# Closing norms split in an attention of eight pairs, and the first steps of the stage behind it made inside that attention

## Chip, cores, metric

One core of a Trainium2 chip runs the whole program, one launch. The metric is the device time in microseconds (us). Its engines, as the profile names them: PE is TensorE (PEld its weight loads), DVE is VectorE, ACT is ScalarE, POOL is GpSimd, SP is SyncE, which starts the DMAs. Each engine works through its own list of instructions in order; they wait for each other by semaphores.

## The reference, cut to what matters

Four layers of gated cross attention and feed forward run on x of 2 x 1024 rows by 256. The change lies in layer 1: its attention ("l1x") and the feed forward behind it ("l1f").

```python
def _L1_xattn_ref(x, latents, mask, g_x, b_x, g_l, b_l, Wq, Wkv, Wout, g_o, b_o):   # 16 heads of 64
    xn, ln = layer_norm(x, g_x, b_x), layer_norm(latents, g_l, b_l)
    q = jnp.einsum('bnd,de->bne', ln, Wq)
    kv = jnp.einsum('bnd,de->bne', jnp.concatenate([xn, ln], axis=1), Wkv)
    ...
    attn = jax.nn.softmax(sim, axis=-1)
    out = jnp.einsum('bhij,bhjd->bhid', attn, v)
    ...
    out = jnp.einsum('bne,ed->bnd', out, Wout)
    return layer_norm(out, g_o, b_o)

def _L1_ffn_ref(x, w1, conv_w, conv_b, w2):
    # bit_linear: act_quant(x) is round(x * 127 / max|x| of the row), weight_quant(w) is
    # clip(round(w / mean|w|), -1, 1), that is ternary weights
    h = bit_linear(x, w1)
    h = depthwise_conv1d(h.transpose(0, 2, 1), conv_w, conv_b).transpose(0, 2, 1)
    return bit_linear(jax.nn.silu(h), w2)

x = x + jnp.tanh(g_xattn[1]) * _L1_xattn_ref(ctx_1024, _layernorm(x), ...)
x = x + jnp.tanh(g_ffn[1]) * _L1_ffn_ref(_layernorm(x), ...)
```

## The kernel before

The stages follow each other; at the end of each, `end_stage` clears the semaphores and lets all engines meet. x stays in SBUF as 16 tiles of 128 rows; four tiles (512 rows) are a chunk n = 0 to 3, and chunks 0 and 1 are batch 0.

**The attention, `cross64` (lines 1420 to 2117), with its order written by `plan64` and `thirds` (1215 to 1270).** Two heads are a pair; 8 pairs by 2 batches are 16 phases `at` = 0 to 15, each in two halves h of 512 queries. A half computes nine score tiles, in three groups: scores, exponentials on ScalarE (L1892), their sum by additions on GpSimd (L1617, L1621), values (L1760). Beside that run the "ring" passes (L1701) and VectorE's maxima (L1989) for the next phase, and in h = 0 the next pair's projections q, k (L1659), c and v (L1682). After the last group of a half comes the output projection "wo" (L1777) of the half before, which VectorE adds to `acc` (L2036, L2038). All of these, other than ring, values and sums, take one of two PSUM slots in turn ("jobs"): job m waits until the slot of job m - 2 is emptied. Every engine walks through the same list of events, and takes those that concern it, so an event's place in the list is its place on each engine.

The norm of chunks 2 and 3 ("norm") stands in phase 0 after the second group of scores: VectorE's statistics (L1953, L1956), GpSimd's variance to the power -0.5 and the shift "lean" (L1556 to L1552), ScalarE's scaling (L1814), all at that one place. The closing norm ("close") of batch 0's two chunks follows the output projection of its last pair, at the ends of halves (7,1) and (8,0): VectorE (L2053, L2056), GpSimd (L1578 to L1552), ScalarE (L1877), GpSimd's scale and addition into x (L1586, L1589). Batch 1's two closings are the stage's tail.

**The feed forward, `ffn1` (2638 to 3090), with `plan1` (2601).** Sixteen groups g (8 blocks of 128 hidden channels by 2 batches): widening matmuls `up` (L2789), VectorE's multiplication with the row's step size (L3017), the convolution as matmuls with diagonal "taps" (`mix`, L2802; two taps and VectorE's third at L3026, or all three on TensorE), SiLU on ScalarE (L2918). `side` says what stands beside which group. Ahead of group 0: both weights and the conv table are loaded (L2715 to L2717), chunks 0 and 1 are normed and quantised (L2965 to L2986), turned (L2764, copied out by ScalarE L2898) and their step sizes turned (L2774, L2904), the first weight's mean is formed (L2990, L2756, L2994), it is made ternary (L3001, L3003, L2908), and GpSimd makes 24 taps (L2744).

## Time and profile before

| | |
|---|---|
| median of 3 runs | 3222.03 us (3221.69 to 3223.55) |
| profiled execution | 3218.73 us, span 3217.0 us |
| mean granted TensorE clock | 0.966 of full speed |
| busy shares of the span | PE 90%, PEld 50%, DVE 50%, ACT 40%, POOL 40% |
| l1x, first to last instruction | 316.1 to 1342.5 us |
| l1f, first to last instruction | 1343.65 to 1482.1 us |

Times in rows are microseconds from the span's start. The share of busy time is a mean over stages; what a change in one stage does is read from that stage's stretch of the trace. "<-" behind an idle time names the instruction whose end released the waiting engine. A matmul of 32-bit data shows as two in the rows.

### The profile page before, as it was taken

How to read it: one execution, taken by the hardware profiler on the slowest of the kernel's cores; microseconds unless marked ns; L12 is line 12 of the kernel's file. 1: busy time of each engine (PE TensorE's matmuls, PEld its weight loads, DVE VectorE, ACT ScalarE, POOL GpSimd, SP SyncE). 2: the span in 40 equal slices, each digit the busy share in tenths (PEclk: the TensorE clock that was granted, in tenths of full speed). 3: DMA queues.
4: the chain of work that ended last, by engine and by line, in shares of the span. 5: the costliest groups of instructions: out<-in, count | busy, mean ns of one | idle time of the engine just before them, and what ended most of it. 6: DMA issues, size and time to landing. Idle time of an engine off the chain costs nothing. (4 is left out here: it accounts for less than half of the span.)

```text
span 3217.0 us, 41894 instructions
## 1 busy us (share of the span) xinstructions
PE 2910.2 (90%) x16085; PEld 1600.9 (50%) x16101; DVE 1620.9 (50%) x3314; ACT 1275.7 (40%) x1809; POOL 1284.9 (40%) x1025
## 2 busy tenths in 40 slices
PE   7999899999999999697988999968887899988798
PEld 3576444444444444244467889843333233322687
DVE  3635564554555555585651222156553787785400
ACT  4442444344344444364521111124333466555232
POOL 2241366665666666701244222215555210000443
PEclk9999999999999999898999999989998899999899
DMA  1410000000000000000025556420001000000476
GB/s 55 109 35 11 28 6 6 11 6 6 6 11 6 6 6 1 27 1 29 1 91 217 195 181 223 178 79 6 7 7 37 9 11 8 11 11 1 143 231 176
DMA packets 76857, 175.74 MB, mean 55 GB/s; under 512 B 19549, under 2 KB 54290, under 8 KB 63860
## 3 DMA queue, kind: packets, MB, share of 16 engines
q0 software_dynamic: 21744, 118.63, 10.8%
q1 hardware_dynamic: 54916, 54.43, 5.6%
q8 instruction: 130, 2.13, 0.3%
q14 instruction: 67, 0.55, 0.1%
HBM read 141.70 MB, written 27.64 MB: 53 GB/s over the span
## 5 line engine op out<-in xcount | busy, mean ns | idle before, releaser
L1621 POOL TENSOR_TENSOR l1x_added<-l1x_added,l1x_probs 128x1024 f32<-128x1024 f32 x224 | 526.9, 2352 | 182.2 <-ACT l1x_probs L1892 158.4
L1892 ACT ACTIVATE l1x_probs<-l1x_slots 128x1024 f32<-128x1024 f32 x256 | 261.5, 1023 | 316.4 <-PE l1x_slots L1745 315.4
L1158 DVE TENSOR_REDUCE l3a_halves<-l3a_ring 128x1 f32<-128x512 f32 x512 | 323.8, 683 | 87.9 <-PE l3a_ring L1000 84.0
L1989 DVE TENSOR_REDUCE l1x_tops<-l1x_ring 128x1 f32<-128x512 f32 x512 | 324.6, 684 | 56.1 <-PE l1x_ring L1701 55.9
L1738 PE MATMUL l1x_slots<-l1x_Q,l1x_K 64*128 64x512 f32 x1152 | 306.5, 610 | 13.3 <-ACT l1x_probs L1892 11.0
L1117 ACT ACTIVATE l3a_probs<-l3a_slots 128x1024 f32<-128x1024 f32 x256 | 248.1, 1021 | 166.0 <-PE l3a_slots L1021 166.0
L1760 PE MATMUL l1x_pv<-l1x_probs,l1x_V 128*64 128x512 f32 x1152 | 268.1, 599 | 0.0
L3628 DVE TENSOR_TENSOR l2f_hh<-l2f_sg,l2f_hid 128x256 f32<-128x256 f32 (+1 forms) x184 | 69.8, 380 | 217.2 <-ACT l2f_sg L3475 217.2
L952 POOL TENSOR_TENSOR l3a_OT<-l3a_raw,l3a_rsum 128x512 f32<-128x512 f32 x16 | 20.2, 1265 | 394.2 <-DVE l3a_rsum L1189 394.2
L3475 ACT ACTIVATE l2f_sg<-l2f_hid 128x256 f32<-128x256 f32 (+1 forms) x184 | 64.5, 351 | 280.6 <-PE l2f_hid L3391 278.3
L3391 PE MATMUL l2f_hid<-l2f_xgT,l2f_gate 128*128 128x256 f32 (+1 forms) x736 | 166.9, 349 | 2.3 <-ACT l2f_xgT L3462 1.5
L1621 POOL TENSOR_TENSOR l3x_added<-l3x_added,l3x_probs 128x1024 f32<-128x1024 f32 x56 | 134.6, 2404 | 80.9 <-ACT l3x_probs L1892 61.4
L1021 PE MATMUL l3a_slots<-l3a_lifted,l3a_K 32*128 32x512 f32 x1024 | 151.7, 642 | 16.6 <-ACT l3a_probs L1117 15.7
L3391 PE MATMUL l2f_hid<-l2f_xgT,l2f_up 128*128 128x256 f32 (+1 forms) x736 | 166.4, 349 | 0.0
L1760 PEld LDWEIGHTS l1x_pv<-l1x_probs,l1x_V 128*64 128x64 f32 x1152 | 82.1, 137 | 160.3 <-issue 130.9
L1617 POOL TENSOR_TENSOR l1x_added<-l1x_probs 128x1024 f32<-128x1024 f32 x32 | 75.3, 2354 | 173.8 <-ACT l1x_probs L1892 173.8
L3403 PE MATMUL l2f_out<-l2f_down,l2f_hh 128*128 128x256 f32 x624 | 140.9, 379 | 0.0
L2012 DVE COPY l1x_raw<-l1x_pv 128x512 f32<-128x512 f32 x32 | 22.1, 691 | 232.0 <-PE l1x_pv L1760 232.0
L1037 PE MATMUL l3a_pv<-l3a_probs,l3a_V 128*32 128x512 f32 x1024 | 137.3, 608 | 0.0
L3391 PEld LDWEIGHTS l2f_hid<-l2f_xgT,l2f_gate 128*128 128x128 f32 x736 | 127.9, 192 | 17.0 <-ACT l2f_xgT L3462 2.3
L3391 PEld LDWEIGHTS l2f_hid<-l2f_xgT,l2f_up 128*128 128x128 f32 x736 | 127.4, 191 | 13.5
L1738 PEld LDWEIGHTS l1x_slots<-l1x_Q,l1x_K 64*128 64x128 f32 x1152 | 104.8, 190 | 54.2 <-ACT l1x_probs L1892 17.8
(709 smaller groups left out, 5314.0 us busy)
## 6 DMA issues: line engine op xcount, KB each, us to landing
l1x_w<-in_l_qkv SPq DMA_DIRECT2D x16, 384.0 KB, 3.1
slots_in<-zeros SPq DMA_DIRECT2D x1, 4992.0 KB, 18.4
l2f_yg<-rows_out SPq DMA_DIRECT2D x8, 512.0 KB, 5.6
l2f_xg<-slots_in SPq DMA_DIRECT2D x15, 272.0 KB, 3.6
slots_in<-zeros SPq DMA_DIRECT2D x1, 2944.0 KB, 19.9
x<-in_x SPq DMA_DIRECT2D x4, 512.0 KB, 7.8
l1f_w<-in_l_w SPq DMA_DIRECT2D x2, 1024.0 KB, 7.1
x<-x SPq DMA_DIRECT2D x4, 512.0 KB, 2.9
```

The costliest lines, as they stand in the source:

```text
L1021: last = nc.tensor.matmul(slots[:, j, :], K[g % 2][rows, i * P:(i + 1) * P], lifted[u % 2][rows, :], start=True, stop=True, tile_position= ...
L1037: last = nc.tensor.matmul(pv[32 * j:32 * j + 32, :], V[:, b, i, col:col + 32], probs[:, n % PROBS, j // 2, j % 2 * CH:j % 2 * CH + CH], st ...
L1117: nc.scalar.activation(probs[:, n % PROBS, pair, :], s2[pair], ACT.Exp).then_inc(s["exp_done"], 1)
L1158: nc.vector.tensor_reduce(halves[:, k % 2, col:col + 1], bank_of(banks[e]), AX.X, ALU.max).then_inc(s["bank_done"], 1)
L1617: ins = nc.gpsimd.tensor_tensor(added[h][:], probs[:, (n - 1) % PROBS, :, :], probs[:, n % PROBS, :, :], ALU.add)
L1621: ins = nc.gpsimd.tensor_tensor(added[h][:], added[h][:], probs[:, n % PROBS, :, :], ALU.add)
L1738: nc.tensor.matmul(out[:, e * HALF:(e + 1) * HALF], K[i][d, kt * P:(kt + 1) * P], Q[i][d, h * HALF:(h + 1) * HALF], start=True, stop=False ...
L1760: last = nc.tensor.matmul(pv[64 * e:64 * e + 64, :], V[i][:, kt, 64 * e:64 * e + 64], probs[:, n % PROBS, e, :], start=kt == 0, stop=kt == ...
L1892: ins = nc.scalar.activation(p, s2[m % 2], ACT.Exp)
L1989: ins = nc.vector.tensor_reduce(tops[:, e * NT + t, h:h + 1], bank, AX.X, ALU.max)
L3391: last = nc.tensor.matmul(hid[:, m % HID, j, 0:cols], wb[i][weight_names[j]][:, col:col + P], xgT[i][:, k, 0:cols], start=k == 0, stop=k = ...
L3403: last = nc.tensor.matmul(out_ps[i][:, t, :], hh[:, k, t * P:(t + 1) * P], wb[i]["down"][:, k * D:(k + 1) * D], start=k == 0, stop=k == MH ...
```

## The change

In the attention, `thirds` gets a table `beside` of what stands after which group of scores; "close" becomes two events: VectorE's and GpSimd's statistics at ("close", n), ScalarE's scaling and GpSimd's additions at ("apply", n). For batch 0 these stand in phases 8 and 9. The norm of chunks 2 and 3 is split in the same way: "norm" after the first group, ScalarE's part ("xnorm") after the second.

`take_ahead` allocates, around both stages, the ternary weights, the quantised rows, step sizes and the conv table. In l1x the weights are loaded into the tile `xn` once it is free, summed (2,0), averaged, made ternary (3,0), copied (3,0) and (4,0), and the second weight likewise in (6,0) to (8,0). Chunks 0 and 1, final after phase 9, are normed, quantised, turned and copied out in phases 11 to 13. "total", "xturn" and "xstep" are jobs with a slot. `ffn1` loses all of this and begins with three blocks' taps; the rest of its taps, and the steps of chunks 2 and 3, stand in `side`.

```diff
-def thirds(phases, pairs, events, job, maxima, turn, sums, steps, close, waiting):
+def thirds(phases, pairs, events, job, maxima, turn, sums, steps, waiting, ahead):
 
     tiles = ((0, 1, 2), (3, 4, 5), (6, 7, NT))
     first_room = (((1, 1, 1, 1), (1, 1, 1, 1), (1, 1, 1, 1)), ((2, 1, 1, 1), (2, 1, 1, 1), (2, 1, 1, 1)))
     later_room = (((0, 0, 0, 0), (1, 1, 1, 1), (1, 1, 1, 1)), ((1, 1, 1, 0), (1, 1, 1, 1), (1, 1, 1, 0)))
+    end = (phases - 1, 1)
+    beside = {(0, 0, 0): [("norm", 2)], (0, 0, 1): [("xnorm", 2)], (0, 1, 0): [("norm", 3)], (0, 1, 1): [("xnorm", 3)],
+              (1, 0, 1): [("bias", 0)], (1, 1, 1): [("bias", 1)], (2, 0, 1): [("bias", 2)], (2, 1, 1): [("bias", 3)]}
+    for n in range(NC - 2):
+        beside[pairs + n, 0, 0] = [("close", n)]
+        beside[pairs + n, 1, 2] = [("apply", n)]
+    for at, *of in ahead:
+        beside.setdefault(at, []).append(tuple(of))
...
+    def others(at, h, g):
+        for kind, *of in beside.get((at, h, g), ()):
+            events.append((kind, None, *of))
...
             scores(at, h, 0)
+            others(at, h, 0)
...
             values(at, h, 0)
-            if at == 0:
-                events.append(("norm", None, 2 + h))
-            if 1 <= at <= 2:
-                events.append(("bias", None, 2 * at - 2 + h))
+            others(at, h, 1)
             scores(at, h, 2)
+            others(at, h, 2)
             values(at, h, 1)
             turn(1)
             if h == 0 and more:
                 job("v", at + 1)
             if last[0] >= 0:
                 job("wo", *last)
-                if last != (phases - 1, 0):
-                    close(*last)
             if at == 0:
                 job("xt", 2 + h)
-    end = (phases - 1, 1)
+            for kind, *of in beside.get((at, h, "jobs"), ()):
+                job(kind, *of)
     values(*end, 2)
     sums(*end)
-    close(phases - 1, 0)
+    events.append(("close", None, NC - 2))
+    events.append(("apply", None, NC - 2))
     job("wo", *end)
-    close(*end)
+    events.append(("close", None, NC - 1))
+    events.append(("apply", None, NC - 1))
...
+                if ahead is not None and at == 3:
+                    sp.dma_start(ahead.conv[:], ahead.conv_in).then_inc(s["conv_loaded"], 16)
+                    sp.wait_ge(s["proj_done"], projected["xt", NC - 1])
+                    sp.dma_start(raw_w.rearrange("p (k m) -> p k m", k=KD), ahead.w_in[0].rearrange("(k p) m -> p k m", p=P)).then_inc(s["raw_loaded"], 16)
+                if ahead is not None and at == 6:
+                    sp.wait_ge(s["ahead_kept"], 2)
+                    sp.dma_start(raw_w.rearrange("p (k m) -> p k m", m=D), ahead.w_in[1].rearrange("(k p) m -> p k m", p=P)).then_inc(s["raw_loaded"], 16)
...
+            def apply(n):
...
+            def size_ahead(n):
+                pool.wait_ge(s["xvar_ready"], n + 1)
+                step.add(pool.tensor_scalar(ahead.size[:, n, :], ahead.mv[:, n, :, 1], EPS, None, ALU.add))
+                step.wait()
+                step.add(pool.tensor_tensor(ahead.size[:, n, :], ahead.size[:, n, :], power[:, 0:CT], ALU.pow))
+                step.wait()
+                lean_out(ahead.lean[:, n, :], ahead.mv[:, n, :, 0], ahead.size[:, n, :]).then_inc(s["xsize_ready"], 1)
...
+            def total_ahead(m, i):
+                out = slot_free(pe, m)
+                pe.wait_ge(s["part_ready"], i + 1)
+                nc.tensor.matmul(out[:, 0:1], c.ones[:], ahead.part[:, i:i + 1], start=True, stop=True).then_inc(s["ahead_psum"], 1)
+
+            def turn_ahead(m, n):
+                out = slot_free(pe, m)
+                pe.wait_ge(s["xquant_ready"], CT * (n + 1))
+                for k in range(KD):
+                    for t in range(CT):
+                        last = nc.tensor.transpose(out[:, k * CH + t * P:k * CH + (t + 1) * P], xn[:, n, t, k * P:(k + 1) * P], c.ident[:])
+                last.then_inc(s["ahead_psum"], 1)
+
+            def steps_ahead(m, n):
+                out = slot_free(pe, m)
+                for t in range(CT):
+                    g = n * CT + t
+                    last = nc.tensor.transpose(out[:, t * P:(t + 1) * P], ahead.step_size[:, g:g + 1].broadcast_to([P, P]), c.ident[:])
+                last.then_inc(s["ahead_psum"], 1)
+
...
+            def weights_ahead(i, half):
+                act.wait_ge(s["ahead_round"], 2 * i + half + 1)
+                nc.scalar.activation(ahead.columns(ahead.wt[i], i, half), ahead.columns(raw_w, i, half), ACT.Identity,
+                                     bias=ahead.shift[:, 0:1]).then_inc(s["ahead_kept"], 1)
+
+            def normalise_ahead(n):
+                act.wait_ge(s["ahead_kept"], 4)
+                act.wait_ge(s["xsize_ready"], n + 1)
+                for t in range(CT):
+                    ins = nc.scalar.activation(xn[:, n, t, :], x[:, n * CT + t, :], ACT.Identity, scale=ahead.size[:, n, t:t + 1], bias=ahead.lean[:, n, t:t + 1])
+                ins.then_inc(s["xnorm_ready"], 1)
+
+            def keep_ahead(m, n):
+                act.wait_ge(s["ahead_psum"], shown["xturn", n])
+                for k in range(KD):
+                    ins = nc.scalar.activation(ahead.xq[:, k, n * CH:(n + 1) * CH], s2[m % 2][:, k * CH:(k + 1) * CH], ACT.Identity, bias=ahead.shift[:, 0:1])
+                ins.then_inc(slot_done[m % 2], 1)
+
+            def rows_ahead(m, n):
+                act.wait_ge(s["ahead_psum"], shown["xstep", n])
+                nc.scalar.activation(ahead.row[:, n * CH:(n + 1) * CH], s2[m % 2][:, 0:CH], ACT.Copy, scale=ahead.mean[:, 0:1]).then_inc(slot_done[m % 2], 1)
+
...
-                elif e[0] == "norm":
+                elif e[0] == "xnorm" or e[0] == "norm" and (e[2] < 2 or rms is not None):
...
+            def sum_ahead(i):
+                dve.wait_ge(s["raw_loaded"], 16 * (i + 1))
+                dve.wait_ge(s["conv_loaded"], 16)
+                nc.vector.tensor_reduce(ahead.part[:, i:i + 1], raw_w, AX.X, ALU.add, apply_absolute_value=True).then_inc(s["part_ready"], 1)
+
+            def mean_ahead(m, i):
+                dve.wait_ge(s["ahead_psum"], shown["total", i])
+                nc.vector.tensor_scalar(ahead.mean[:, i:i + 1], s2[m % 2][:, 0:1], 1.0 / raw_w.shape[1] / P, 1e-5, ALU.mult, ALU.max).then_inc(slot_done[m % 2], 1)
+                slot_used(dve, m)
+                ahead_step.add(nc.vector.reciprocal(ahead.unit[:, i:i + 1], ahead.mean[:, i:i + 1]))
+
+            def ternary_ahead(i, half):
+                at = ahead.columns(raw_w, i, half)
+                ahead_step.wait()
+                ahead_step.add(nc.vector.tensor_scalar(at, at, ahead.unit[:, i:i + 1], ROUND, ALU.mult, ALU.add))
+                ahead_step.wait()
+                nc.vector.tensor_scalar(at, at, ROUND - 1.0, ROUND + 1.0, ALU.max, ALU.min).then_inc(s["ahead_round"], 1)
+
+            def stats_ahead(n):
+                dve.wait_ge(out_ready[n], 1)
+                if n:
+                    dve.wait_ge(s["xvar_ready"], n)
+                for t in range(CT):
+                    step.add(nc.vector.bn_stats(stats[:, t, :], x[:, n * CT + t, :]))
+                step.wait()
+                for t in range(CT):
+                    ins = nc.vector.bn_aggr(ahead.mv[:, n, t, :], stats[:, t, :])
+                ins.then_inc(s["xvar_ready"], 1)
+
+            def quantise_ahead(n):
+                chunk, cols = xn[:, n, :, :], slice(n * CT, (n + 1) * CT)
+                dve.wait_ge(s["xnorm_ready"], n + 1)
+                if n:
+                    dve.wait_ge(s["xquant_ready"], CT * n)
+                xquant_step.add(nc.vector.tensor_reduce(ahead.top[:], chunk, AX.X, ALU.max, apply_absolute_value=True))
+                xquant_step.wait()
...
+                for t in range(CT):
+                    nc.vector.tensor_scalar(chunk[:, t, :], chunk[:, t, :], ahead.scale[:, t:t + 1], ROUND, ALU.mult, ALU.add).then_inc(s["xquant_ready"], 1)
+
...
+    a.steps = (((2, 0, 0), "wsum", 0), ((2, 0, "jobs"), "total", 0), ((3, 0, 0), "tern", 0, 0), ((3, 0, 0), "tern", 0, 1),
+               ((3, 0, 2), "wkeep", 0, 0), ((4, 0, 2), "wkeep", 0, 1),
+               ((6, 0, 0), "wsum", 1), ((6, 0, "jobs"), "total", 1), ((7, 0, 0), "tern", 1, 0), ((7, 0, 0), "tern", 1, 1),
+               ((7, 0, 2), "wkeep", 1, 0), ((8, 0, 2), "wkeep", 1, 1),
+               ((11, 0, 0), "xstats", 0), ((11, 0, 0), "xstats", 1), ((11, 0, 2), "xput", 0), ((12, 0, 2), "xput", 1),
+               ((12, 0, 0), "xquant", 0), ((13, 0, 0), "xquant", 1),
+               ((12, 0, "jobs"), "xturn", 0), ((12, 0, "jobs"), "xstep", 0), ((13, 0, "jobs"), "xturn", 1), ((13, 0, "jobs"), "xstep", 1))
+    return a
...
 def plan1(hidden):
 
     groups = 2 * hidden
-    plan = [("stats", 0), ("stats", 1), ("sum", 0), ("total", 0), ("quant", 0), ("mean", 0), ("turn", 0), ("step", 0), ("quant", 1),
-            ("weights", 0, 0), ("turn", 1), ("step", 1), ("weights", 0, 1)]
-    side = {0: [("stats", 2)], 1: [("sum", 1)], 2: [("quant", 2), ("total", 1)], 3: [("mean", 1), ("turn", 2), ("step", 2), ("stats", 3)],
-            5: [("quant", 3)], 6: [("turn", 3), ("step", 3)], 7: [("weights", 1, 0)]}
+    plan = [("taps", 0, 3)]
+    side = {0: [("stats", 2), ("taps", 3, hidden)], 2: [("norm", 2), ("stats", 3)], 3: [("quant", 2)], 4: [("turn", 2), ("step", 2), ("norm", 3)],
+            5: [("quant", 3)], 6: [("turn", 3), ("step", 3)]}
...
-            sp.dma_start(w[0][:].rearrange("p (k m) -> p k m", k=KD), io["l1_w1"].rearrange("(k p) m -> p k m", p=P)).then_inc(s["w1_loaded"], 16)
-            sp.dma_start(conv[:], io["l1_conv"]).then_inc(s["conv_loaded"], 16)
-            sp.dma_start(w[1][:].rearrange("p (k m) -> p k m", k=MH), io["l1_w2"].rearrange("(k p) m -> p k m", p=P)).then_inc(s["w2_loaded"], 16)
...
-                pool.wait_ge(s["var_ready"], n + 1)
+                pool.wait_ge(s["var_ready"], n - 1)
...
-                if n == 1:
-                    pool.wait_ge(s["conv_loaded"], 16)
-                    for m in range(MH):
-                        for j in range(3):
-                            pool.tensor_scalar(taps[:, m, j, :], c.ident[:], conv[:, m, j:j + 1], None, ALU.mult).then_inc(s["taps_ready"], 1)
+
+            def set_taps(lo, hi):
+                for m in range(lo, hi):
+                    for j in range(3):
+                        pool.tensor_scalar(taps[:, m, j, :], c.ident[:], conv[:, m, j:j + 1], None, ALU.mult).then_inc(s["taps_ready"], 1)
```

## Rows read from the trace of the kernel before

**Rows 1.** Stretches: us, then busy us of each engine, clock, DMA share, GB/s
```profile
486.30:546.36 60.06, 59.09 (x329) 26.11 (x329) 32.97 (x51) 25.03 (x28) 42.20 (x19) 1.00 0.02 7
...
1343.65:1361.10 17.45, 6.23 (x26) 5.48 (x28) 15.43 (x41) 7.52 (x13) 15.15 (x32) 0.50 0.38 122
1361.10:1411.20 50.10, 44.61 (x135) 20.47 (x137) 38.75 (x72) 30.09 (x42) 8.67 (x16) 0.98 0.00 0
```

**Rows 2.** Timeline, VectorE: start, us, line, operation, idle before; projection added
```profile
785.33 1.22 DVE L2038 TENSOR_TENSOR l1x_acc<-l1x_acc,l1x_slots 128x1024 f32<-128x1024 f32 x1 [4.16 <-PE l1x_slots L1777]
...
820.45 1.22 DVE L2038 TENSOR_TENSOR l1x_acc<-l1x_acc,l1x_slots 128x1024 f32<-128x1024 f32 x1 [6.93 <-PE l1x_slots L1777]
...
845.39 1.22 DVE L2038 TENSOR_TENSOR l1x_acc<-l1x_acc,l1x_slots 128x1024 f32<-128x1024 f32 x1 [4.15 <-PE l1x_slots L1777]
...
888.56 1.22 DVE L2038 TENSOR_TENSOR l1x_acc<-l1x_acc,l1x_slots 128x1024 f32<-128x1024 f32 x1 [6.93 <-PE l1x_slots L1777]
...
918.51 1.22 DVE L2036 COPY l1x_acc<-l1x_slots 128x1024 f32<-128x1024 f32 x1 [2.75 <-PE l1x_slots L1777]
```

**Rows 3.** Timeline, the first closing norm of batch 0
```profile
850.54 2.07 ACT L1877 ACTIVATE l1x_acc<-l1x_acc,l1x_olean,l1x_osize 128x256 f32<-128x256 f32 x4 [6.05 <-POOL l1x_olean L1552]
...
853.57 2.08 PE L1738 MATMUL l1x_slots<-l1x_Q,l1x_K 64*128 64x512 f32 x4 [5.56 <-ACT l1x_probs L1892]
...
856.01 8.30 PE L1659 MATMUL l1x_slots<-l1x_lT,l1x_w 128*128 128x512 f32 x16
```

**Rows 4.** Timeline, phase 0, the norms of chunks 2 and 3
```profile
376.98 2.07 ACT L1814 ACTIVATE l1x_xn<-x,l1x_lean,l1x_size 128x256 f32<-128x256 f32 x4 [6.96 <-POOL l1x_lean L1552]
...
380.10 2.08 PE L1738 MATMUL l1x_slots<-l1x_Q,l1x_K 64*128 64x512 f32 x4 [3.96 <-ACT l1x_probs L1892]
...
410.99 0.40 PE L1701 MATMUL l1x_ring<-l1x_Kb,l1x_Qb 64*128 64x512 bf16 x2 [1.99 <-DVE l1x_tops L1989]
411.22 1.88 PE L1738 MATMUL l1x_slots<-l1x_Q,l1x_K 64*128 64x512 f32 x4
```

**Rows 5.** Timeline, ordinary halves (7,0) and the start of (7,1)
```profile
789.06 7.13 PE L1659 MATMUL l1x_slots<-l1x_lT,l1x_w 128*128 128x512 f32 x16
...
798.97 0.69 DVE L2012 COPY l1x_raw<-l1x_pv 128x512 f32<-128x512 f32 x1 [12.42 <-PE l1x_pv L1760]
...
818.52 1.89 PE L1777 MATMUL l1x_slots<-l1x_wo,l1x_OT 128*128 128x256 f32 x8
...
818.72 1.02 ACT L1855 ACTIVATE l1x_V<-l1x_slots 128x1024 f32<-128x1024 f32 x1 [5.59 <-PE l1x_slots L1682]
...
822.33 0.39 PE L1701 MATMUL l1x_ring<-l1x_Kb,l1x_Qb 64*128 64x512 bf16 x2 [0.52 <-DVE l1x_tops L1989]
...
823.84 1.02 PE L1738 MATMUL l1x_slots<-l1x_Q,l1x_K 64*128 64x512 f32 x4
```

**Rows 6.** Timeline, the feed forward's start and its first groups
```profile
1349.63 16.09 POOL L2744 TENSOR_SCALAR l1f_taps<-ident,l1f_conv 128x128 f32<-128x128 f32 x24
...
1361.96 2.47 PE L2789 MATMUL l1f_up<-l1f_xq,l1f_w1t 128*128 128x512 bf16 x6 [0.20 <-ACT l1f_xq L2898]
...
1364.27 3.60 PE L2802 MATMUL l1f_mixed<-l1f_h,l1f_taps 128*128 128x512 f32 x8
...
1372.01 3.24 PE L2802 MATMUL l1f_mixed<-l1f_h,l1f_taps 128*128 128x512 f32 x7 [3.27 <-ACT l1f_act_out L2918]
...
1381.67 1.04 PE L2764 MATMUL l1f_misc<-ident,l1f_xn 128*128 128x128 f32 x8
...
1382.54 0.60 PE L2774 MATMUL l1f_rows<-ident,l1f_step_size 128*128 128x128 f32 x4
...
1384.34 1.25 ACT L2898 ACTIVATE l1f_xq<-l1f_misc,l1f_whole_part 128x512 bf16<-128x512 f32 x2
...
1407.83 3.60 PE L2802 MATMUL l1f_mixed<-l1f_h,l1f_taps 128*128 128x512 f32 x8
```

**Rows 7.** One tile's instructions: count, ns least/median/most, first and last start
```profile
L2003 DVE CAST l1x_W<-l1x_top x17: 184/686/2212, 349.1 to 1273.8; 128x16 bf16<-128x16 f32 x15, 128x8 bf16<-128x8 f32 x2
```

214 lines of the change are left out of this document (113 added, 101 removed).

## The prediction

> **What bounds the kernel now.** I read the table of stretches first, then the page's order of stages, then the timeline of the two stages that the change touches. TensorE is the engine to watch: in an ordinary phase of the eight-pair attention it is busy 59.09 of 60.06 us at full clock [rows 1], so there nothing but TensorE's own work counts, and any other engine's step is free until TensorE waits for it. The phases repeat to the hundredth: VectorE's add of the output projection closes each half, and the ordinary halves take 820.45 - 785.33 = 35.12 us (with the next pair's projections) and 845.39 - 820.45 = 24.94 us [rows 2]. That regularity is the measuring rod: where a half is longer, something stalls. It is longer in three places, and the change touches all three.
>
> First, the closing norms of batch 0: the next two halves take 888.56 - 845.39 = 43.17 and 918.51 - 888.56 = 29.95 us [rows 2]. Second, phase 0, where the norms of chunks 2 and 3 are made. Third, the seam to the next stage: for 17.45 us after that stage's start TensorE is busy 6.23 us, at a granted clock of 0.50, which is the lower of its two levels, 1.2 GHz, while VectorE is busy 15.43 [rows 1].
>
> **Closing norms.** Before, VectorE's statistics, GpSimd's power and ScalarE's scaling follow each other at one place in the order of all engines. ScalarE sits idle 6.05 us until GpSimd's lean is there, then scales for 2.07, and all that time the exponentials behind it wait; TensorE waits 5.56 us for an exponential and resumes at half rate: 2.08 us for four matmuls that take 1.02 elsewhere, and 8.30 for a projection pair that takes 7.13 [rows 3, 5]. After, the statistics stand in the next (at,0) half and ScalarE's part two thirds of a phase later, when its input is long there. The loss was (43.17 - 35.12) + (29.95 - 24.94) = 8.05 + 5.01 = 13.06 us. New price: four scalings of ScalarE, 2.07 us (the twin in rows 4), fall behind the last exponential of a half, where ScalarE idles about as long before it copies the turned maxima, a copy not needed at once; GpSimd, which makes two additions more, is busy 42.20 of 60.06 us in a phase [rows 1]. If that cover failed, at most 2.07 per closing comes back. I take **-13.1**, bounds -9 and -13.1.
>
> **Norms of chunks 2 and 3 in phase 0.** The same pattern: ScalarE idles 6.96 us for GpSimd, normalises for 2.07, TensorE waits 3.96 and then runs a score at half rate, 2.08 against 1.02 [rows 4, 5]. With the statistics a third earlier this goes: 3.96 + 1.06, and I estimate 0.5 for the half rate that goes on behind it: 5.5. In the second half TensorE waits 1.99 for VectorE, which is busy with the statistics, and its score takes 1.88 instead of 1.02 [rows 4, 5]: 1.99 + 0.86 = 2.85, less what the statistics cost at their new place, where VectorE is also busy. That lies between 0 and the 1.99 they cost now; I take 0.45, as VectorE has a pause there. Together **-7.9**, bounds -5 and -8.5.
>
> **What is added to the attention.** VectorE's, ScalarE's and GpSimd's new steps are put into (at,0) halves. VectorE idles 12.42 us there ahead of its copy of the raw values, ScalarE 5.59 ahead of its copy of V [rows 5]. All that VectorE did in the old seam is 15.43 us, ScalarE 7.52 [rows 1]; the second weight is as large as the first. This is spread over nine halves: no half gets more than two steps of VectorE (a sum, two ternary halves, one quantising, or two statistics) and one of ScalarE besides its copies. Each fits its pause, so I cost them at nothing; if the cover is gone, a step costs its own length. SyncE's two loads of weights (1 MB each) stand behind loads of the pair's weights that are needed a phase later: nothing.
>
> TensorE's new jobs are not covered. A job takes one of two PSUM slots, so the next score waits for whoever empties the slot two before. At the ordinary seam of halves the projection ends into VectorE's add at 820.45, lasting 1.22 [rows 2]; the first score does not wait for it, the second ring pass starts at 822.33 after a wait of 0.52 for VectorE, and the next score but one at 823.84 [rows 5]. With a "total" job in between, the first score needs the slot that the add empties at 821.67, ends at about 823.0, and the ring pass follows at 823.1: +0.75. With "xturn" and "xstep" the order is projection, eight transposes (1.04), four (0.60), and the first score needs ScalarE's copy of the turned rows (1.25) [rows 6]: transposes end at about 821.4, the copy at 822.8, the ring pass starts at 824.05: +1.7. There are two of each: 2 x 0.75 + 2 x 1.7 = **+4.9**. Bounds: VectorE's wait of 0.52 absorbed and nothing more, +2; each of the six jobs costing 1.7, +10. One more memset ahead of the stage's start is 0.1 and lies in the rounding.
>
> **The next stage.** Its start is at 1343.65 (first boundary of the seam's window [rows 1]). Before, the first mixing matmul started at 1364.27, 20.6 us later, the second group's at 1372.01 or 28.4 later [rows 6]. After, weights and rows are there. The four widening halves take 2 x 0.41 us each at the rate of 2.47 us for six after the old pause [rows 6]; VectorE spreads the first as the second runs, so mixing starts at about 3.7. GpSimd's taps must be there: 16.09 us for 24 is 0.67 each, three by 2.4 us, six by 4.4, so they are not late. The clock: rows after a pause show the lower level first, so I charge mixing 0.4 us more, bounds 0 and the 1.17 that the projection lost in rows 3. Mixing of group 0 ends at about 7.6, and group 1 starts at 8.4: 28.4 - 8.4 = 20.0 earlier. Before, group 1 also waited for ScalarE, which normalised chunk 2 and loaded a table ahead of its first SiLU; both leave that path. From group 1 to group 7 took 1407.83 - 1372.01 = 35.82 us before [rows 6]; the same matmuls remain, less a one-column total. But chunks 2 and 3 are quantised one or two groups later, and ScalarE's four scalings (2.07) delay a SiLU that mixing waits for: between 0 and 2.07, I take 1.4. From group 7 on the order is the old one, and the second weight's ternary work, hidden before, is gone. **-18.6**, bounds -14 (half rate through group 0, twice the SiLU delay) and -21.
>
> **The sum.** -13.1 - 7.9 + 4.9 - 18.6 = -34.7 us. The profiled execution takes 3218.73 us for a span of 3217.0, so it would be 3184.0; it is 3.3 us under the median 3222.03 of the runs shown, and I forecast that median: 3222.0 - 34.7 = **3187**. The bounds give 3222 - 9 - 5 + 10 - 14 = 3204 and 3222 - 13.1 - 8.5 + 2 - 21 = 3181.
>
> **Rivals.** (A) *VectorE and GpSimd hold each other up.* VectorE's small cast of the maxima takes from 0.184 to 2.212 us for 8 or 16 columns [rows 7], 2.03 us more in the worst case, with GpSimd adding beside it. The moved steps have some 26 instructions of that kind; 26 x 2.03 = 52.8 us. Four halves take them, each with 12.42 - 3.1 = 9.3 us of VectorE's pause left (3.1 is my estimate of one quantising or one pair of ternary halves, a fifth of the 15.43 in rows 1): 37.2 are hidden and 15.6 reach TensorE, so 3203. Against it: GpSimd makes only two additions in that part of a half, then idles. The Trainium skill ("SBUF — State Buffer", section "SBUF: two separate sides") says that VectorE's fast forms and GpSimd lock one port pair for a whole instruction and that the loser blocks fully. By that rule, and two additions per half, the waits would all be hidden and the sum stays; the spread of the cast agrees with such a lock. (B) *The split does not take the closing stall away*, because ScalarE still meets a step whose input is late: 13.1 come back, 3200. Against it: the input is made two thirds of a phase, some 40 us, before. (C) *Slower.* Each engine runs its list in order, so one late step blocks everything behind it. Twelve halves get new or moved steps in the attention; the old closing shows the price of one such block, 8.05 us. At 12 x 8.05 = 96.6 against gains of 39.6 the kernel would be 57 us slower, 3279; it turns slower from 3.3 us per half on. Against it: nearly every step reads what was finished at least a third of a phase before; only the six TensorE jobs sit right where TensorE's next score needs their slot. (D) *The change does nothing for the seam*, as TensorE is cold and the first groups wait for VectorE and ScalarE in any order: then the gain there is only the work taken off VectorE's 15.43 us, some 9, and the result is 3197.
>
> **How the numbers follow.** Forecast 0.68 (3181 to 3195 of its own), A 0.08, B 0.06, D 0.12, C 0.04, and 0.02 for no effect at all. What a measurement of this kernel can tell from no change is about 0.2%, 6.4 us; forecast, A, B and D are all faster by more. Faster 0.93, same 0.03, slower 0.04. The range 3180 to 3204 takes in the forecast, A, B and D.
>
> **What would show it.** In the profile after: halves of 35.1 and 24.9 us across the batch's seam, with ScalarE's closing scaling in an idle stretch (right for the closings); no wait of 3 us of TensorE in phase 0; the halves after (2,0), (6,0), (12,0), (13,0) longer by 0.75, 0.75, 1.7, 1.7, and no other half longer; first mixing matmul some 4 us after the stage's start, the eighth group's at about 45.6. A half that carries only steps of VectorE or ScalarE and is longer than ordinary makes the cover wrong; a seam that gains under 14 us makes the walk through the groups wrong.

## The result and the profile after

| | before | after |
|---|---|---|
| median | 3221.86 us, 4 runs (3212.04 to 3223.55) | 3176.74 us, 4 runs (3170.84 to 3181.93) |
| profiled execution, span | 3217.0 us | 3178.3 us |
| mean granted TensorE clock | 0.966 | 0.972 |
| busy share of PE, DVE | 90%, 50% | 91%, 51% |

The ratio of the times is 0.9864, with a 95% interval of 0.9839 to 0.9888: 45 us less, where 35 were forecast. The direction and the places are those of the forecast. The time lies under the range, whose low end was 3180: the gain was sized too low. The sections below say where, and how much of the 45 us is the sample of executions.

The table of stretches of the changed kernel: first an ordinary phase with steps for the next stage in it, then the next stage's first 17.45 and first 50.10 us (columns: stretch, length, busy us of PE, PEld, DVE, ACT, POOL, granted clock, DMA share, GB/s).

```profile
533.07:593.13 60.06, 59.09 (x330) 26.16 (x329) 37.04 (x55) 26.09 (x28) 39.23 (x17) 1.00 0.03 8
1321.12:1338.57 17.45, 17.02 (x41) 7.20 (x43) 11.20 (x27) 7.25 (x10) 17.03 (x36) 0.82 0.00 0
1321.12:1371.22 50.10, 47.98 (x140) 22.06 (x144) 35.59 (x70) 26.79 (x39) 18.75 (x39) 0.94 0.00 0
```

A phase is 60.06 us long as before, with VectorE busy 4.07 us more in it [rows 1]. In the seam TensorE is busy 17.02 of 17.45 us, against 6.23 [rows 1].

Timeline of the changed kernel across the batch's seam: VectorE adds the output projections, and ScalarE's closing scaling (start, length, engine and line, operation, idle time before it).

```profile
834.48 1.22 DVE L2134 TENSOR_TENSOR l1x_acc<-l1x_acc,l1x_slots 128x1024 f32<-128x1024 f32 x1 [4.16 <-PE l1x_slots L1817]
869.60 1.22 DVE L2134 TENSOR_TENSOR l1x_acc<-l1x_acc,l1x_slots 128x1024 f32<-128x1024 f32 x1 [6.93 <-PE l1x_slots L1817]
...
890.47 2.06 ACT L1943 ACTIVATE l1x_acc<-l1x_acc,l1x_olean,l1x_osize 128x256 f32<-128x256 f32 x4
...
894.54 1.23 DVE L2132 COPY l1x_acc<-l1x_slots 128x1024 f32<-128x1024 f32 x1 [4.15 <-PE l1x_slots L1817]
```

The halves are 35.12 and 24.94 us, where they were 43.17 and 29.95 [rows 2], and the scaling follows other work of ScalarE with no idle time, where it stood 6.05 us waiting [rows 3].

Timeline of the changed kernel in phase 0, which answers to [rows 4]:

```profile
366.99 2.06 ACT L1880 ACTIVATE l1x_xn<-x,l1x_lean,l1x_size 128x256 f32<-128x256 f32 x4
...
373.09 1.02 PE L1778 MATMUL l1x_slots<-l1x_Q,l1x_K 64*128 64x512 f32 x4
...
401.01 0.39 PE L1741 MATMUL l1x_ring<-l1x_Kb,l1x_Qb 64*128 64x512 bf16 x2 [0.79 <-DVE l1x_tops L2085]
401.23 1.02 PE L1778 MATMUL l1x_slots<-l1x_Q,l1x_K 64*128 64x512 f32 x4
```

The score that ran 2.08 us behind a wait of 3.96 now takes 1.02 and does not wait; the one of 1.88 behind 1.99 takes 1.02 behind 0.79.

Timeline of the changed kernel, the added jobs ("total" in half (2,0), "xturn" and "xstep" in (12,0)) and the first groups of the next stage:

```profile
507.90 0.28 PE L1823 MATMUL l1x_slots<-ahead_part,ones 128*128 128x1 f32 x2
...
509.38 1.13 PE L1778 MATMUL l1x_slots<-l1x_Q,l1x_K 64*128 64x512 f32 x4 [0.88 <-DVE l1x_acc L2134]
...
1109.65 1.04 PE L1830 MATMUL l1x_slots<-ident,l1x_xn 128*128 128x128 f32 x8
1110.72 1.27 ACT L1976 ACTIVATE ahead_xq<-l1x_slots,ahead_shift 128x512 bf16<-128x512 f32 x2 [1.58 <-PE l1x_slots L1830]
1111.12 0.65 PE L1837 MATMUL l1x_slots<-ident,ahead_step_size 128*128 128x128 f32 x4 [0.44 <-DVE l1x_acc L2134]
...
1112.04 1.13 PE L1778 MATMUL l1x_slots<-l1x_Q,l1x_K 64*128 64x512 f32 x4
...
1321.54 3.39 PE L2951 MATMUL l1f_up<-ahead_xq,ahead_w1t 128*128 128x512 bf16 x7 [11.04 <-PEq L88]
1324.72 4.92 PE L2964 MATMUL l1f_mixed<-l1f_h,l1f_taps 128*128 128x512 f32 x8
...
1330.34 5.32 PE L2964 MATMUL l1f_mixed<-l1f_h,l1f_taps 128*128 128x512 f32 x12
...
1365.95 3.60 PE L2964 MATMUL l1f_mixed<-l1f_h,l1f_taps 128*128 128x512 f32 x8
```

The score behind a "total" waits for VectorE's add, as the prediction had it. Behind "xturn" and "xstep" it starts just after the end of ScalarE's copy (1110.72 + 1.27 = 1111.99), the step that the prediction named there; ahead of it "xstep" waits 0.44 for the add. Mixing starts 3.60 us after the stage's start (1321.12), and its eighth group 44.83 after it.

**Where the time went, by stretches.** Ends of stretches are rows of each trace: the first ring pass of the eight-pair attention, VectorE's adds of output projections, its multiplication in the last closing (6.04 us behind the last add in every profile; F starts there), the first statistics of the following stage (l2x), the end of the span. The three profiles of the kernel before are the first one and the runs before_again and before_early; of the changed kernel the first one, after_again and after_third (below). Each column is one execution, in us.

| stretch | before, three profiles | after, three profiles | mean change |
|---|---|---|---|
| A, start to first ring pass | 337.5, 336.8, 331.7 (early matmuls) | 335.8, 335.7, 337.1 | not touched |
| B, to the first add (phase 0) | 86.1, 86.0, 85.9 | 75.7, 75.7, 75.7 | -10.3 |
| C, the two halves behind the closings | 73.1, 75.0, 75.0 | 60.1, 60.1, 60.1 | -14.3 |
| D, the four halves that got jobs | 99.8 each | 103.9 each | +4.1 |
| T, to the last output projection's add | 9.85, 8.23, 8.23 | 8.23, 8.23, 9.89 | 0 |
| F, last closing's multiplication to the stage behind the feed forward | 144.1, 147.6, 147.7 | 125.3, 125.3, 125.3 | -21.1 |
| G, from there to the end | 1733.7, 1734.8, 1731.1 | 1736.4, 1739.0, 1739.6 | not touched |

B, C, D and F are the change: -38.1 in the first pair of profiles (86.1 - 75.7 = 10.4; 13.0; 18.8; less 4.1) and -41.6 as means of three. Every other half of the attention has the same length in both kernels, to 0.02 us: 35.12 or 24.94, but for one of 36.49 behind phase 0 and two of 22.26 and 22.16 at the end. A, T and G have the same code in both kernels (before_early apart, in A), and over all profiles of this document each differs from execution to execution: G by 11 us, A by 7, T by 1.7. In these three pairs G is longer in the changed kernel every time, by 5.1 us as a mean; that the change causes it is not shown.

### The profile page after: what moved, and what is told of

Same layout as the page of the kernel before. It is cut to its first block and busy times, and to the rows that moved or that the text cites. A ratio compares the mean times of both kernels' runs of the same rounds, so it can differ in the third digit from the quotient of the medians.

```text
span 3178.3 us, 41890 instructions
## 1 busy us (share of the span) xinstructions
PE 2899.5 (91%) x16085; PEld 1596.6 (50%) x16101; DVE 1625.7 (51%) x3316; ACT 1276.5 (40%) x1810; POOL 1285.3 (40%) x1026
## 5 line engine op out<-in xcount | busy, mean ns | idle before, releaser
L3515 PEld LDWEIGHTS l2f_hid<-l2f_xgT,l2f_gate 128*128 128x128 f32 x736 | 127.7, 191 | 16.9 <-ACT l2f_xgT L3586 2.3
L3515 PEld LDWEIGHTS l2f_hid<-l2f_xgT,l2f_up 128*128 128x128 f32 x736 | 127.4, 191 | 13.5
L1000 PE MATMUL l3a_ring<-l3a_Kb,l3a_Qb 32*128 32x512 bf16 x512 | 100.9, 386 | 33.7 <-DVE l3a_halves L1158 31.3
## 6 DMA issues: line engine op xcount, KB each, us to landing
slots_in<-zeros SPq DMA_DIRECT2D x1, 4992.0 KB, 18.4
```

The lines of the kernel that those rows point to most:

```text
L1000: last = nc.tensor.matmul(bank_of(banks[e]), Qb[g % 2][rows, at:at + P], Kb[g % 2][rows, keys], start=True, stop=True, tile_position=(32 * ...
L3515: last = nc.tensor.matmul(hid[:, m % HID, j, 0:cols], wb[i][weight_names[j]][:, col:col + P], xgT[i][:, k, 0:cols], start=k == 0, stop=k = ...
```

## The experiments

Times are medians, each compared with the kernel before on the same chip: 3222.75 us (11 runs) for after_again, norms_back, closings_back and attention_only; 3218.3 (15 runs) for early, before_early, bridge and cover; 3221.85 (9 runs) for after_third, ahead_only and early_bridge.

**after_again** and **after_third**: the changed kernel, unchanged.

> The changed kernel once more. Theory 1: its terms are those of the traces (closings -13.1, norms of chunks 2 and 3 -9.1, added jobs +4.1, seam -18.9: -37 us), and what lay beyond in the first result is TensorE's rate after short pauses, which differs from one execution to the next; so the stages that the change leaves alone, the tail of the attention (9.85 us before, 8.23 after) and the start of phase 0 differ between two profiles of this kernel by 1 to 2 us each, and the median lies 35 to 42 us under the kernel before. Rival: the change itself is worth 42 to 46; the tail is 8.2 again, the phase-0 start again 1.25 us shorter than before, and the median 42 to 48 us under.

> The changed kernel once more, on the chip of the three runs beside it. Theory 1 (the sum of the four terms is -36.9 us, and the rest of the distance to the kernel before is the lower level of TensorE's clock after short pauses, which falls differently in every execution): the median lies 35 to 42 us under the kernel before; every half of the eight-pair attention is as in the first profile to 0.05 us, and the stages behind it, whose code is unchanged, differ from the first profile by up to 8 us in sum. Rival (those stages are reproducible too): they agree within 1 us.

Measured: 3182.84 us (3181.93 to 3183.93), ratio 0.9882 [0.9866, 0.9898], 39.9 under before; and 3181.07 us (3171.24 to 3186.24), ratio 0.9863 [0.984, 0.9885], 40.8 under. Both are inside the theory's 35 to 42, and their times lie in the forecast's range, near its low end; the 45 of the first comparison is the largest of the three. In after_again two of the rival's three signs came all the same: the tail is 8.23 again and phase 0 has its 75.7 again, where the theory had them move by 1 to 2 us; its median alone speaks for the theory. In after_third the tail is 9.89 us and not 8.23 (T), and G is 3.2 us longer than in the first profile: those stretches are not reproducible to 1 us, so the rival of that run falls. The four terms are reproducible: B, C, D and F agree to 0.1 us in the three profiles.

**norms_back**: statistics and scaling of chunks 2 and 3 at one place again.

```diff
-beside = {(0, 0, 0): [("norm", 2)], (0, 0, 1): [("xnorm", 2)], (0, 1, 0): [("norm", 3)], (0, 1, 1): [("xnorm", 3)],
+beside = {(0, 0, 1): [("norm", 2), ("xnorm", 2)], (0, 1, 1): [("norm", 3), ("xnorm", 3)],
```

> The changed kernel with the norms of chunks 2 and 3 back at one place in phase 0. Theory 1: phase 0 is 9.1 us longer than in the changed kernel (6.0 in its first half, 3.1 in its second), nothing else moves; the time lies 28 us under the kernel before. Rival, that the split is worth 10.4 or more: 10.4 to 12 us longer.

Measured: 3187.61 us (3181.72 to 3190.59), ratio 0.9895 [0.9879, 0.9911], 4.8 over after_again where 9.1 were expected. Its timeline has the old pattern back, PE's score and ScalarE's scaling in phase 0:

```profile
374.23 2.07 ACT L1880 ACTIVATE l1x_xn<-x,l1x_lean,l1x_size 128x256 f32<-128x256 f32 x4 [6.96 <-POOL l1x_lean L1578]
...
377.36 2.08 PE L1778 MATMUL l1x_slots<-l1x_Q,l1x_K 64*128 64x512 f32 x4 [3.96 <-ACT l1x_probs L1958]
```

Waits and lengths are those of [rows 4]. B is 85.3 us, 9.6 longer: near the theory's 9.1, and short of the rival's 10.4. That the whole is only 5.2 longer in span (3185.9 against 3180.7) comes from F (124.0, 1.4 shorter) and G (1735.6, 3.4 shorter), where nothing was edited. By the whole alone the run decides nothing, as the intervals of the two ratios overlap.

**closings_back**: each closing's two steps again behind the output projection.

```diff
-    for n in range(NC - 2):
-        beside[pairs + n, 0, 0] = [("close", n)]
-        beside[pairs + n, 1, 2] = [("apply", n)]
...
                 job("wo", *last)
+                if last[0] == pairs - 1:
+                    events.append(("close", None, last[1]))
+                    events.append(("apply", None, last[1]))
```

> The changed kernel with the closing norms of batch 0 back at one place behind their projection. Theory 1: the two halves behind take 43.2 and 30.0 us again, 13.1 us more than in the changed kernel; the time lies 24 us under the kernel before. Rival, that the stall in those halves was another one (weights, POOL): under 6 us more.

Measured: 3192.18 us (3187.21 to 3195.6), ratio 0.991 [0.9896, 0.9924], 9.3 over after_again where 13.1 were expected. The halves are 42.51 and 29.94 us, C is 12.4 longer, so the rival (under 6) falls; the tail is 9.74, 1.5 longer; G is 5.8 shorter. The same stall, in closings_back, the kernel before and before_again, in this order:

```profile
842.65 2.08 PE L1778 MATMUL l1x_slots<-l1x_Q,l1x_K 64*128 64x512 f32 x4 [5.56 <-ACT l1x_probs L1958]
...
845.09 7.64 PE L1699 MATMUL l1x_slots<-l1x_lT,l1x_w 128*128 128x512 f32 x16
```

The kernel before has the same wait of 5.56, the same 2.08, and 8.30 for the projections [rows 3]; before_again:

```profile
852.80 2.08 PE L1738 MATMUL l1x_slots<-l1x_Q,l1x_K 64*128 64x512 f32 x4 [5.56 <-ACT l1x_probs L1892]
...
855.24 8.84 PE L1659 MATMUL l1x_slots<-l1x_lT,l1x_w 128*128 128x512 f32 x16
...
896.50 2.08 PE L1738 MATMUL l1x_slots<-l1x_Q,l1x_K 64*128 64x512 f32 x4 [2.04 <-ACT l1x_probs L1892]
```

The stretches of some 9 us behind the wait show the granted clock (third number from the end), first of closings_back, then of before_again:

```profile
842.65:846.65 4.00, 4.00 (x9) 1.47 (x10) 0.00 (x0) 1.88 (x2) 3.92 (x3) 0.56 0.01 4
846.65:852.00 5.35, 5.35 (x14) 2.38 (x13) 0.00 (x0) 1.94 (x2) 4.55 (x2) 1.00 0.00 0
```

```profile
852.80:856.80 4.00, 4.00 (x8) 1.50 (x9) 0.00 (x0) 1.88 (x2) 3.92 (x3) 0.50 0.00 0
856.80:862.00 5.20, 5.20 (x11) 2.20 (x10) 0.00 (x0) 1.32 (x2) 4.53 (x2) 0.82 0.01 3
```

Wait and program are the same at this first closing; 7.64, 8.30 and 8.84, where the full rate is 7.13 [rows 5], differ by how long TensorE stays at its lower level (0.50, 1.2 GHz) behind the wait. In before_again the second closing's score also runs at it (2.08 behind 2.04); in the first profile it took 1.13 behind 1.51. So the two closings together have a price of 12.4 (closings_back) to 15.0 us (before_again).

**attention_only**: the changed attention with `plan1` and `ffn1` of the kernel before.

```diff
-            ahead = take_ahead(nc, both, io)
-            cross64(nc, c, "l1x", ..., out_ln=(io["l1_go"], io["l1_bo"]), ahead=ahead)
-            ffn1(nc, c, "l1f", 5, io, ahead)
+        cross64(nc, c, "l1x", ..., out_ln=(io["l1_go"], io["l1_bo"]))
+        ffn1(nc, c, "l1f", 5, io)
```

> The kernel before with the split norms and closings alone; the feed forward makes its weights and rows itself, the attention takes no added jobs. Theory 1: 13.1 + 9.1 = 22 us under the kernel before, every ordinary half 35.12 or 24.94 us, the feed forward 139.6 us long as before. Rival, that the gains of the seam and of the splits overlap: 26 us or more under.

Measured: 3194.01 us (3188.9 to 3197.21), ratio 0.9917 [0.9902, 0.9931], 28.7 under before. By the whole that is the rival's number, by stretches it is the theory's: B -9.2, C -13.0, F 144.1 as before, all ordinary halves, so 22.2. The profiled span is 27.7 shorter; what is left lies in A (330.1 us, 7.4 shorter), T (-1.6) and G (+3.5). A was shortened by the program's first matmuls, on TensorE, of this run and then of after_again:

```profile
17.82 0.66 PE L427 MATMUL l0x_slots<-l0x_mask_in,l0x_mask_rows 1*128 1x154 f32 x2
18.40 0.79 PE L425 MATMUL l0x_slots<-l0x_cT,l0x_wk 128*128 128x154 f32 x4
```

```profile
17.81 0.88 PE L427 MATMUL l0x_slots<-l0x_mask_in,l0x_mask_rows 1*128 1x154 f32 x2
18.62 1.40 PE L425 MATMUL l0x_slots<-l0x_cT,l0x_wk 128*128 128x154 f32 x4
...
22.89 1.40 PE L425 MATMUL l0x_slots<-l0x_cT,l0x_wk 128*128 128x154 f32 x4
```

The same work at the same moment: a group takes 0.79 us in the one execution from 18.4 us on, and still 1.40 in the other at 22.9. The granted clock stands at 1.00 in both tables of stretches there, so the lower rate is read from the lengths of the matmuls alone. By the first ring pass it makes 5.6 us. The run cover (below) rises as early (0.79 from 18.6 us on) and has an A of 330.5.

**early** and **before_early**: the changed kernel and the kernel before, with TensorE kept busy before its first real matmul.

```diff
+            if name == "l0x":
+                for _ in range(12):
+                    nc.tensor.matmul(pv[:, 0:256], c.ident[:], c.zeros[:, 0:256], start=True, stop=True)
```

> The changed kernel, with twelve 256-column matmuls of TensorE put ahead of its first real one, while it waits for the first norm (output unused). Theory 1 (executions of one kernel differ mostly by when TensorE's clock rises in the first 30 us of the program, so the time missed my range for a reason that has nothing to do with the change): the first matmuls run at the full level, the stretch up to the first full-rate row is some 6 us shorter than in the profiles of the changed kernel, the median falls by 5 to 8 us under the repeat, to about 3176, and the executions lie within 4 us of each other. Rival (the spread comes from anywhere in the program): at most 2 us, and the same spread.

> The kernel before, with the same twelve matmuls ahead of its first real one. Theory 1: the beginning of both kernels is then alike, this one is 5 to 8 us under the kernel before, and the run labelled early is 36 to 38 us under this one (13.1 closings + 9.1 phase 0 + 18.9 next stage - 4.1 added jobs = 37.0, with up to 1.6 for the last output projection). Rival (part of the 40 to 45 us measured was the beginning of the program, by luck): under 34.

Measured: early 3170.38 us (3163.47 to 3175.78), ratio 0.9848 [0.9831, 0.9865]; before_early 3210.76 us (3207.34 to 3216.39), ratio 0.9978 [0.9967, 0.9989], 7.5 under before. Both begin at the full rate (0.79 for such a group from 16.9 us on), and at 31 us early is 7.1 ahead of after_again; but before the first ring pass 3.3 of these are lost again (A 331.9 against 335.7), and the executions still lie 12 us apart. So the beginning is one source of the spread and not the main one: of the theory only the sign and size of the gain hold, and the rival is right about the spread. Between the two, 40.4 us, more than the 36 to 38 expected: B -10.2, C -15.0, D +4.1, F -22.4, in sum -43.4, with T +1.6, G -1.9 and A +0.2. The rival (under 34) falls.

**bridge**: busy matmuls across the seam to the next stage.

```diff
                 out = slot_free(pe, m)
+                if final:
+                    for _ in range(9):
+                        nc.tensor.matmul(out[:, 0:CH], ones_b[:], W[:, 0:8, :]..., start=True, stop=True)
                 pe.wait_ge(s["ring_done"], ring_of[at, h] + 1)
...
                 last.then_inc(s["wo_psum"], 1)
+                if final:
+                    keep_busy(38)
```

> The changed kernel, with nine busy matmuls in front of the last output projection's wait for VectorE (into the slot that it then overwrites) and 38 behind it, which carry TensorE to the start of the next stage. Theory 1 (the first widening and mixing groups run at the lower level because of the pause of 11.04 us before them): the seven widening matmuls take 1.8 in place of 3.39, the first mixing group 3.6 in place of 4.92, and the next stage is about 2.3 us shorter (bounds 1 and 3). Rival (that stretch waits for VectorE and GpSimd, not for the rate): under 0.7, the first mixing matmul still starts 3.6 us after the stage.

Measured: 3171.62 us (3171.01 to 3172.61), ratio 0.9854 [0.9839, 0.9869]. The timeline of TensorE at the seam:

```profile
1310.62 8.37 PE L1670 MATMUL l1x_pv<-l1x_W,l1x_ones_b 128*128 128x512 bf16 x38
1321.46 1.02 PE L2957 MATMUL l1f_up<-ahead_xq,ahead_w1t 128*128 128x512 bf16 x4 [2.47 <-PEq L88]
...
1323.96 3.60 PE L2970 MATMUL l1f_mixed<-l1f_h,l1f_taps 128*128 128x512 f32 x8
```

The granted clock of the first 3.5 us, and of the next 5:

```profile
1321.46:1325.00 3.54, 3.11 (x11) 1.27 (x12) 2.80 (x9) 1.24 (x1) 3.54 (x13) 1.00 0.01 2
1325.00:1330.00 5.00, 5.00 (x15) 2.13 (x15) 4.06 (x9) 2.27 (x3) 4.66 (x10) 1.00 0.00 0
```

In the changed kernel the first 17.45 us had 0.82. Here the first group is at the full level, mixing starts 2.50 us behind the first widening matmul where it started 3.18 behind it, and F is 123.5 against 125.3: 1.8 of the 2.3 expected. Not all of this is shown to be the bridge's: in norms_back and ahead_only, which have no bridge and wait the same 11.05 us, the first mixing group takes 3.60 too, and F is 124.0 and 123.8. The median moved by more, because G is 1728.7 us, 8 to 11 shorter than in the three profiles of the changed kernel.

**cover**: work that nobody needs beside the ordinary halves, to find where the pauses end.

```diff
+    for at, n in ((4, 3), (5, 5), (10, 6), (14, 7)):
+        beside.setdefault((at, 0, 0), []).extend([("fill", 0)] * n)
+    beside.setdefault((1, 0, 2), []).extend([("scale", n) for n in range(9)])
...
+                    nc.vector.tensor_reduce(ahead.filled[:, ...], x[:, 8:16, :]..., AX.X, ALU.add)
...
+                    nc.scalar.activation(ahead.scaled[:, e[2], :], x[:, 8:12, :]..., ACT.Copy)
```

> The changed kernel with work that nobody needs in ordinary halves: VectorE sums of 2048 columns (2.28 us each) at the place of the moved steps, three in half (4,0), five in (5,0), six in (10,0), seven in (14,0), and nine ScalarE copies of 1024 columns (1.14 us each) ahead of the copy of V in (1,0). Theory 1 (a moved step is free until the engine's pause is used up: 12.42 us for VectorE, some 9 for ScalarE): halves (4,0) and (5,0) stay at 35.12; (10,0) is 1.3 longer and (14,0) 3.5; (1,0) 1.5 to 2.5. Rival A (VectorE and GpSimd hold each other up): already (4,0) and (5,0) are longer, by 2 us or more, and VectorE's sums stretch beyond 2.28.

Measured: 3180.77 us (3178.05 to 3186.32), ratio 0.9887 [0.9871, 0.9903]. Halves (4,0) 35.13, (5,0) 35.12, (10,0) 35.12, (14,0) 37.10; the half behind ScalarE's nine copies 26.41, 1.46 longer, at the low end of the 1.5 to 2.5 expected. The sums, and the half with seven of them:

```profile
L2227 DVE TENSOR_REDUCE ahead_filled<-x x21: 2277/2278/2281, 592.2 to 1209.5; 128x1 f32<-128x2048 f32 x21
```

```profile
1196.36 15.44 DVE L2227 TENSOR_REDUCE ahead_filled<-x 128x1 f32<-128x2048 f32 x7
...
1213.05 0.39 PE L1744 MATMUL l1x_ring<-l1x_Kb,l1x_Qb 64*128 64x512 bf16 x2 [1.80 <-DVE l1x_tops L2090]
```

No sum is stretched, and up to six are free, where the theory let six cost 1.3. Seven take 15.44 us and cost 1.97, not 3.5, so the cover is 13.5 us, 1.1 more than the pause of 12.42 [rows 5]; slack of the ring passes behind would account for that, but is not shown. So rival A's signs are absent here; but sums are not the kind of step that GpSimd's additions hold up (the rivals below), so this run measures how long the cover is and not whether VectorE is held up. The change puts 4.07 us more of VectorE into the phase shown above (37.04 against 32.97 [rows 1]), so the steps in that phase were far from the end of their cover, and no half with steps of VectorE or ScalarE alone is longer.

**ahead_only**: the changed kernel with the two diffs of norms_back and closings_back together.

> The changed kernel with the closing norms and the norms of chunks 2 and 3 back at their old places: only the next stage's weights and rows are made in the attention. Theory 1 (the four terms add up): closing halves of 42.5 to 43.7 and 29.9 to 31.3 us, four halves longer by 0.58, 0.58, 1.49, 1.49, the next stage 120.8 us long; in sum 22.2 us slower than after_third (13.1 + 9.1), 14.8 faster than the kernel before. Rival (the ahead steps and the old closings meet on an engine and cost together): more than 26 slower than after_third, with halves other than these longer.

Measured: 3198.94 us (3198.09 to 3206.25), ratio 0.9938 [0.9922, 0.9954], 22.9 under before and 17.9 over after_third. B is 85.8, C 73.0, the four halves are as in the changed kernel, F 123.8, and no other half is longer. Against after_third the parts make 10.2 + 13.0 - 1.5 = 21.7, near the 22.2 expected; the whole is less, as G is 1731.0 this time, 8.6 shorter. The rival's extra cost (over 26, other halves longer) is not there.

**before_again**: the kernel before, a second profile, nothing edited.

> The kernel before, profiled a second time. Theory 1: ordinary halves of 35.12 and 24.94 to 0.02 us; the closing halves, the tail and the unchanged stages differ from the first profile by 0.5 to 3 us each, by whether TensorE runs at the lower level behind a pause. Rival: all within 0.3 us.

Measured: one time, 3222.91 us, span 3221.2. Ordinary halves as before; C 75.03 against 73.12, T 8.23 against 9.85, F 147.6 against 144.1, which is more than the 3 us that the theory allowed. For the rest the theory holds, and with it the reading of [rows 2] as one sample of a stall that is at times 2 us dearer.

**early_bridge**: the diffs of early and bridge together in the changed kernel, the version that the experiments point to.

> The changed kernel with both sets of busy matmuls, at the beginning of the program and from the last output projection to the next stage. Theory 1 (both stretches ran at the lower level, and the gains add): first real matmul of the program at the full level, first mixing group 3.6 us; 7.2 us from the beginning and 1.8 from the next stage, so 9 under after_third, some 46 under the kernel before. Rival (what is gained at the beginning is given back by other pauses): under 4.

Measured: 3167.93 us (3165.81 to 3170.78), ratio 0.9831 [0.9817, 0.9845], 53.9 under before and 13.1 under after_third; the intervals of these two just touch. That is more than the 9 and 46 expected. By stretches against after_third: A -5.3, T -1.7, F -0.9, and G -8.5, which no edit touches. A has the 331.9 of early, and its 5.3 us are the first edit's. T and F lie at 8.17 and 124.5, where profiles without the bridge have 8.2 to 9.9 and 123.8 to 125.3; the first mixing group takes 4.12 us, not the 3.6 expected, so here the bridge did not hold the full level. That the gains of the two edits add is not shown, and why G is shorter is open.

## Why the prediction was right or wrong

**Closings, -13.1: right in kind, its bound wrong.** The first pair of profiles gave 13.06, and ScalarE's scaling lies where no one waits. But the upper bound was the one measured stall, and the same stall cost 12.4 to 15.0 us in five profiles. The mean of three is -14.3.

**Phase 0, -7.9: mis-sized, its second half misread.** The first place cost 6.0 us in the first profile of before and 6.5 to 7.1 in the four others that have it, against 5.5: the lower rate behind the wait lasted longer than the estimated 0.5. The second place cost 3.1 us in all five, against 2.4. The prediction took VectorE's wait of 1.99 and the half rate behind it as the whole loss. In before_again no half rate follows that wait (the score takes 1.02 us), and TensorE then waits for an exponential instead, as ScalarE has stood until GpSimd's lean was there:

```profile
411.81 2.07 ACT L1814 ACTIVATE l1x_xn<-x,l1x_lean,l1x_size 128x256 f32<-128x256 f32 x4 [6.93 <-POOL l1x_lean L1552]
...
414.84 1.13 PE L1738 MATMUL l1x_slots<-l1x_Q,l1x_K 64*128 64x512 f32 x4 [1.63 <-ACT l1x_probs L1892]
```

So the second half has the pattern of the first, and VectorE's wait is only part of it: 0.79 of it is there after the change too. Besides, the phase's first scores ran at the lower rate in the first profile of before (1.25 us), which no step had; attention_only has the same there with the new phase 0, and its B is 76.9, so that part is not the split's work. In before_again and before_early these scores run at the full rate and the first place is dearer instead. In sum -10.2 to -10.4, beyond the bound of -8.5.

**Added jobs, +4.9: right, 4.1.** A "total" costs 0.57 and not 0.75, "xturn" with "xstep" 1.49 and not 1.7, each in its half and nowhere else; the score behind waits for what the prediction named.

**Next stage, -18.6: near in its rows by two misses that cancel, low as a term.** Mixing starts at 3.60 (forecast 3.7), the second group at 9.22 (8.4: the lower rate took 1.3 us from the first group and not 0.4). The 1.4 for ScalarE's scalings are not seen: from group 1 to group 7 it is 35.61 us (1330.34 to 1365.95), against 35.82 before. So the eighth group starts at 44.83 (45.6), and the first pair gave -18.8. But the kernel before takes 144.1 to 147.7 us for this stretch and the changed one 125.3; the mean is -21.1, just outside the bound of -21. Most of the 3.5 us lie in one group, the second group's mixing behind its wait for ScalarE, in the first profile of before and then in before_again:

```profile
1372.01 5.39 PE L2802 MATMUL l1f_mixed<-l1f_h,l1f_taps 128*128 128x512 f32 x12 [3.27 <-ACT l1f_act_out L2918]
```

```profile
1371.58 8.34 PE L2802 MATMUL l1f_mixed<-l1f_h,l1f_taps 128*128 128x512 f32 x12 [3.49 <-ACT l1f_act_out L2918]
```

The granted clock of the 6 us from 1372 on is 1.00 in the one and 0.54 in the other. The rows that the term was priced from happened to have the full rate there.

**Sum and range: here it failed.** The step that failed is the price of the stalls taken away: each was taken from one execution, as if its length were fixed, and the range was then made of the bounds of these terms alone. The sum of -34.7 stands against -38.1 in the same pair of profiles, and -41.6 as a mean. Of these 6.9 us, 1.2 are the closings, 2.4 phase 0, 0.8 the jobs and 2.5 the next stage. And the range had no share for what one kernel's executions do among themselves: 11 us in the first comparison's runs of either kernel, and up to 11 us in G, whose code the change doesn't touch. With the -38.1 of the first pair the time would have been 3183.9, inside the range; all twelve runs of the changed kernel have a median of 3181.9, inside it too. That the first four fell below it is in part the sample.

**The rivals.** A is right in its mechanism and far off in its price. VectorE's cast of the maxima has the same spread after the change as before it [rows 7], and some of the moved steps are held up as well. First the casts and the eight quantising steps of chunks 0 and 1 (least, median and most in ns), then the dearest of these steps beside GpSimd's addition:

```profile
L2099 DVE CAST l1x_W<-l1x_top x17: 185/686/2105, 347.5 to 1252.8; 128x16 bf16<-128x16 f32 x15, 128x8 bf16<-128x8 f32 x2
L2213 DVE TENSOR_SCALAR l1x_xn<-l1x_xn,ahead_scale x8: 344/350/2483, 1077.8 to 1140.1; 128x256 f32<-128x256 f32 x8
```

```profile
1078.58 2.35 POOL L1657 TENSOR_TENSOR l1x_added<-l1x_probs 128x1024 f32<-128x1024 f32 x1 [3.34 <-ACT l1x_probs L1958]
1078.59 2.48 DVE L2213 TENSOR_SCALAR l1x_xn<-l1x_xn,ahead_scale 128x256 f32<-128x256 f32 x1
```

The step ends 0.14 us behind the addition. Two of the eight are held up so, and two of the eight ternary steps (2.85 in place of 0.69 us, and 1.34 in place of 0.75): 7.0 us in all where A had 52.8, and none of the halves concerned is longer by it, as the pauses cover them. B falls with the ordinary halves at the batch's seam, C since no half is longer but the four with jobs, D with F.

## What to carry to other kernels

A stall of TensorE costs its wait, and then what runs at the lower rate behind it, and the second part is not a constant: take the same stall from two or three profiled executions before pricing it, and let the upper bound be the dearest of them. Whoever forecasts a time to a few tenths of a per cent has to put the spread of the unchanged rest into the range, as its own term. And an order in which each engine's step stands where its input is long finished is nearly free, as long as the step fits the pause of its engine; what TensorE itself takes on is the only part that was paid for.
